# First expert layer: another order of the next group's row norm, gate and coefficient transposes and of the context's quantisation

### Which function is being tuned?

```python
h = layernorm(x)
s = softmax(h @ gate_w.T)                        # 16 experts in 4 groups
c = s * (expert is in the best 2 groups, and in the best 4 of those)
a = silu(h @ w1[e]) * (h @ w3[e])                # INTER = 128, for each expert e
x = x + tanh(g) * (sum_e c[:, e] * (a @ w2[e]) + shared(h))   # shared: inner width 256, as 2 more experts
...
# the next attention quantises its inputs, the context among them, per token:
scale = 127 / max(abs(rms_norm(ctx)))
cq = clip(round(rms_norm(ctx) * scale), -128, 127) / scale
```

### What was edited?

In the first group, the splits of the remaining ten weights (w 8 to w 17) move from the experts 0 to 9 to the experts 2 to 11. In all groups the context's quantisation moves from the experts 2, 3, 4, 5 to 5, 6, 8, 9; the row norm from 5, 6, 7 to 0, 1, 4; the two transposes from 8 to 7 and the gate logits from 9 to 8; the five gate steps from 10 to 14 to 9 to 13. The coefficient transposes stay at 15 and the split of the next group's rows at 16. In the last group the four steps that quantise x move from 8 to 11 to 10 to 13. On the queue engine, the first two spread coefficient pairs are waited for before the last weights are loaded.

```diff
         for e in range(NE0):
-            if part == "first" and AHEAD + e < NE0:
-                order.append(("w", AHEAD + e))
+            if part == "first" and 2 <= e < 2 + NE0 - AHEAD:
+                order.append(("w", AHEAD + e - 2))
             order += hidden(e + 3)
-            if 2 <= e < 6:
-                order.append(("qc", e - 2))
-            if 5 <= e < 5 + len(dve):
-                order.append(dve[e - 5])
+            if e in (5, 6, 8, 9):
+                order.append(("qc", (5, 6, 8, 9).index(e)))
+            if e in (0, 1, 4):
+                order.append(dve[(0, 1, 4).index(e)])
+            if 10 <= e < 7 + len(dve):
+                order.append(dve[e - 7])
+            if e == 7:
+                order += pe[0:2]
             if e == 8:
-                order += pe[0:2]
-            if e == 9:
                 order += pe[2:]
-            if following == 1 and 10 <= e < 10 + GATES[1]:
-                order.append(("gate", e - 10))
+            if following == 1 and 9 <= e < 9 + GATES[1]:
+                order.append(("gate", e - 9))
             if following == 1 and e == 10 + GATES[1]:
                 order.append(("ct",))
...
                 spread_pair(0, 0)
                 spread_pair(0, 1)
+                sp.wait_ge(spread_in[0], 16)
+                sp.wait_ge(spread_in[1], 16)
             sp.wait_ge(d_full, st.d("wo", GB - 1) + 1)
```

More of the change, by code:

```diff
@@ L764, in _ @@
                         spread_pair(i, two)
-                        if two == 4 and i + 1 < NG:
+                        if two == 7 and i + 1 < NG:
                             sp.wait_ge(cq_read, i + 1)
```

### Where does the old version spend its time?

How to read it: one execution, slowest core, us unless ns; L and a number is a source line. 1 busy time by engine, 2 the same in 40 slices (tenths; PEclk the granted TensorE clock), 3 DMA queues, 4 the chain that set the end, 5 groups by cost and what they waited for, 6 DMA issues and landing times.

```text
span 1549.5 us, 30602 instructions
## 1 busy us (share of the span) xinstructions
PE 1337.2 (86%) x11514; PEld 1123.8 (73%) x11538; DVE 935.4 (60%) x2077; ACT 580.1 (37%) x1043; POOL 478.5 (31%) x553
## 2 busy tenths in 40 slices
PE   5899999998769989899886776589998889987997
PEld 4677787877658878778665654368887677766997
DVE  5763828377485665567468765856565355543774
ACT  3261624326333232322254542125552265542222
POOL 0260524328362322323425542311110031110332
PEclk9899999999889999999877866899998999996998
DMA  5100000020310112111310000000000000000000
GB/s 197 55 2 1 15 0 14 1 89 1 123 65 27 48 55 69 54 47 63 113 60 2 1 1 1 0 1 16 27 14 1 0 15 15 14 1 1 14 14 28
DMA packets 20412, 48.88 MB, mean 32 GB/s; under 512 B 4760, under 2 KB 11680, under 8 KB 19040
## 3 DMA queue, kind: packets, MB, share of 16 engines
q1 hardware_dynamic: 20320, 47.64, 8.8%
HBM read 45.40 MB, written 2.23 MB: 31 GB/s over the span
## 4 chain that ended last, share of the span: by engine, by line
PE 36%; issue 32%; DVE 14%; POOLq 5%; POOL 5%; ACT 3%; DVEq 3%; DMA 1%; SPq 0%; ACTq 0%
PE s_pair L970 6%; PE d_bank L970 6%; PE a_bank L970 5%; PE t_pair L970 3%; PE t_pair L1249 2%; PE s_pair L1249 2%; PE s_pair L1089 2%; POOLq L928 2%; PE d_bank L1089 2%; DVE work_q L1880 1%; DVE xn L1704 1%; POOLq L828 1%; PE t_pair L1133 1%; DVE work_k L1889 1%; PE s_pair L1125 1%
## 5 line engine op out<-in xcount | busy, mean ns | idle before, releaser
L1779 DVE TENSOR_REDUCE cmxs<-s_pair 128x8 f32<-128x1024 f32 x96 | 117.2, 1220 | 66.9 <-PE s_pair L1125 65.6
L1133 PE MATMUL t_pair<-work_q,work_k 32*128 32x128 f32 x1536 | 154.6, 320 | 0.0
L1125 PE MATMUL s_pair<-work_k,work_q 32*128 32x256 f32 x768 | 118.7, 430 | 35.5 <-DVE cmxs L1779 18.6
L842 POOL TENSOR_TENSOR work_k_r<-work_k,work_k_r 128x512 fp32r<-128x512 f32 x56 | 74.3, 1327 | 187.7 <-ACT work_k_r L1516 187.7
L1133 PEld LDWEIGHTS t_pair<-work_q,work_k 32*128 32x128 f32 x1536 | 129.6, 207 | 2.3
L1125 PEld LDWEIGHTS s_pair<-work_k,work_q 32*128 32x128 f32 x768 | 76.9, 204 | 51.4 <-issue 36.4
L821 POOL TENSOR_TENSOR rstds<-nv,minus_half 128x4 f32<-128x4 f32 x31 | 33.2, 1069 | 256.8 <-DVE nv L1690 256.7
L871 POOL TENSOR_TENSOR prob<-prob,rden 128x512 f32<-128x512 f32 x64 | 66.5, 1039 | 97.3 <-DVE rden L1796 96.7
L1516 ACT ACTIVATE work_k_r<-work_k 128x512 fp32r<-128x512 f32 x56 | 35.4, 632 | 162.3 <-DVE work_k L1889 135.2
L1130 PE MATMUL t_pair<-c_hi 12*128 12x128 bf16 x768 | 89.8, 230 | 1.8 <-ACT c_hi L1440 1.6
L906 POOL TENSOR_TENSOR c_hi<-cmxs,ones 128x16 bf16<-128x16 f32 x48 | 10.8, 225 | 201.8 <-DVE cmxs L1779 201.5
(11 more groups left out here) (543 smaller groups left out, 4279.5 us busy)
## 6 DMA issues: line engine op xcount, KB each, us to landing
x_hi<-coef_rows SPq DMA_DIRECT2D x16, 512.0 KB, 3.8
c_hi<-coef_rows SPq DMA_DIRECT2D x16, 512.0 KB, 3.9
ctxT<-in_ctxT SPq DMA_DIRECT2D x12, 512.0 KB, 3.5
w_ffn<-in_w SPq DMA_DIRECT2D x3, 1024.0 KB, 9.2
w_ffn<-in_w SPq DMA_DIRECT2D x1, 2304.0 KB, 8.3
work_v<-in_ctx SPq DMA_DIRECT2D x4, 512.0 KB, 4.1
w_ffn<-in_we SPq DMA_DIRECT2D x1, 2048.0 KB
out<-x SPq DMA_DIRECT2D x4, 512.0 KB, 2.9
```

What stands on the lines that cost most here:

```text
L842: pool.tensor_tensor(act_lo[e % 4], act0[:, e % 2, :], act_hi[e % 4].bitcast(F32), ALU.subtract).then_inc(act_split, 1)
L1125: mm_s = pe.matmul(s_pair[:, e, f * 256:(f + 1) * 256].rearrange("p (e k) -> p e k", e=2), qT[strip(r), f, seq], kTm[strip(r), f, :, seq], ...
L1133: mm_t = pe.matmul(t_pair[:, e, m * P:(m + 1) * P], kTm[strip(r), f, m % 2, seq_t], qT[strip(r), f, seq_t], start=False, stop=True)
L1779: dve.tensor_reduce(cmxs[:, j // 2 % 2, 2 * (j % 2):2 * (j % 2) + 2, :], s_pair[:, :, :].rearrange("p e (m k) -> p e m k", m=4), AX.X, ALU.max
```

### How fast was the old version?

| | |
|---|---|
| median of 3 runs | 1547.59 us (1544.02 to 1547.7) |
| profiled execution, its own time | 1551.23 us |
| its span | 1549.5 us |
| TensorE busy, share of the span | 1337.2 us, 86% |
| VectorE busy | 935.4 us, 60% |
| ScalarE busy | 580.1 us, 37% |
| GpSimd busy | 478.5 us, 31% |
| mean granted TensorE clock | 0.913 of full speed |

### What was expected?

The prediction took TensorE to bound this stretch. It summed 21.8 (xn waits) + 9 (coefficient waits) + 6 (clock) - 6 - 2 (new waits) = 28.8 us, plus up to 2 us from spreads, giving 1518 us, range 1504 to 1536.

### Did it help?

New time over old: 0.9879, so faster.

The changed kernel takes 1529.6 us (median of 4 runs, 1520.02 to 1532.57) against 1547.4 us before (4 runs, 1544.02 to 1547.7). The ratio is 0.9879, 95% interval [0.9833, 0.9925]: 17.8 us less. The profiled execution took 1532.57 us, its span is 1530.8 us.

A forecast was written before the change was run, and what follows sets the result against it.

The forecast's parts named there:

- the forecast's sum: Whole kernel: 21.8 + 9 + 6 - 6 - 2 = 28.8 us saved, plus up to 2 us from spreads.
- The forecast took these waits to vanish: Transposes of the next group's normed rows: TensorE's 21.8 us of xn waits vanish with the row norm three experts ahead.
- up to 2 us: Transfer queues: up to 2 us gained from spreads that no longer share the queues with the last weights.
- the gates move one expert (some 4 us) ahead, more than each 3.5 us wait: I count 9 of 10.5 us: Coefficient transposes in the layer: earlier gates remove 9 us of TensorE's three coefficient waits, 10.5 us in all.
- about 6 us again, perhaps 2 us in the other groups: First group: VectorE falls about 10 us behind, TensorE waits about 6 us; other groups perhaps 2 us.
- The clock term: TensorE in the layer: with shorter waits the granted clock comes back, worth 6 us in all.
- The feared way to the slow side: First group: late weight splits chain TensorE to VectorE, stops lower the clock, 40 us lost, 1556 us; held unlikely (slower: 0.03).
- VectorE's operations in the first group to be stretched: First group, experts 8 to 12: VectorE's operations run stretched, 3.39 us for four scalings, adding to its backlog.

### Why the prediction held, and which of its terms did not

The kernel became 17.8 us faster, 1547.4 to 1529.6 us, where 1518 us was forecast, with a range of 1504 to 1536 us. In the profiled executions the layer itself became 20.6 us shorter, 356.8 to 336.1 us, where the forecast's sum was 28.8 us.

**The main cause: VectorE no longer does the next group's row norm behind the context's quantisation; the other parts of the change pay only together with that.** Before, TensorE waited three times, 21.8 us in all, for the normed rows of the next group. The forecast took these waits to vanish, and they did. Shown by putting back: the whole change with the row norm alone put back takes 1555.36 us, ratio 1.0038 [1.0014, 1.0061], with 26.5 us of these waits. Shown by parts, on the kernel before: the row norm alone moved gives a ratio of only 0.9972 [0.9955, 0.9989] and a layer 4.7 us shorter; the load of the next group's context alone moved behind the last pair of spread coefficients gives 1.0004 [0.9985, 1.0023] and the same layer; both together give 0.9914 [0.9889, 0.9939] and 9.5 us. So the load's place gives nothing without the early norm, and with it the norm pays three times as much. The other 11.2 us of the layer's 20.6 came with the remaining parts. What the whole change takes with only the load left in its old place was not tried.

**What the forecast did not see** is why the norm alone pays so little. It spoke of the spread coefficients only as sharing the transfer queues with the last weights, for "up to 2 us". That gave nothing: VectorE's first product with them starts 6.04 us after the group's split in both kernels. What mattered in that queue was its order. The context load waits for the quantisation, and the coefficients of the next experts stand behind it. With the row norm early and the load left in place, VectorE stood 14.4 us for those coefficients, against 3.4 us before, and TensorE got 13.2 us of new waits for ScalarE's silu output; with the load moved too, VectorE's 14.4 us went to nothing and TensorE's 13.2 us to 6.8 us. Those 6.8 us lie in the first group and are VectorE's backlog: the expert's product stands behind the quantisation's four scalings of 3.35 us, and ScalarE and then TensorE wait for it. In the whole change, where the quantisation stands later, only 1.3 us of such waits are left.

**The step that failed: "the gates move one expert (some 4 us) ahead, more than each 3.5 us wait: I count 9 of 10.5 us".** The coefficient waits in the layer rose from 10.5 to 13.0 us, 11.5 us off. Logits and gates do stand one expert earlier, and TensorE did gain that expert: in the second group it came for the coefficients 28.5 us after the start of its logits, 24.3 us before the change, 4.2 us more. But the coefficients took 4.0 us longer as well, 31.9 against 27.9 us, and in the first group 8.7 us longer, 36.1 against 27.4 us. The end of the quantisation now stands right ahead of the gate steps, and from 553.6 to 576.0 us of the second group VectorE has no gap over 0.32 us. With some 4 us of quantisation work a group left out of the whole change, the coefficients were ready 2.6, 2.2 and 2.4 us sooner and the waits fell to 7.4 us. With the quantisation put back to experts 2 to 5 and the rest of the change kept, the waits even fell to 2.8 us, but the kernel was no faster for it (the layer 335.5 against 336.1 us): the first group's waits for ScalarE came back, and in the second group TensorE, at a lower granted clock, merely came later, after 31.7 us. The forecast had counted the same backlog once, as a wait of 8 us elsewhere ("about 6 us again, perhaps 2 us in the other groups"), and had at the same time taken the gates to be on time. Apart from the coefficient waits only 1.3 us of new wait came. So the cost side was 3.8 us (2.5 and 1.3), and the gain of 9 us did not come.

**The clock term was too large.** Forecast were 6 us. What is left of the layer's gain after its waits is 2.6 us: 21.8 - 2.5 - 1.3 + 2.6 = 20.6 us. TensorE's own busy time in the layer fell by about as much, 323.0 to 320.2 us, for the same 1818 instructions. By groups the rest is 1.4 and 1.1 us in the second and third, 0.9 us in the fourth (where TensorE ran five instructions fewer between the marks, at a granted clock of 1.00 in both kernels, so that this is work counted elsewhere) and -0.8 us in the first: 98.8 - 89.8 = 9.0 us there, against 13.9 us of wait gone and 2.8 and 1.3 us come. In the first group nothing was regained: the granted clock fell to 0.80 and 0.86 of full speed in the two stretches of 5 us from 455.9 us on, and to 0.50 behind the 6.1 us wait for coefficients. The first of these falls is not tied to the new 1.3 us wait, which ended at 452.9 us: TensorE's products ran at full pace (0.39 us each) behind it, and at 0.63 us only from 459 to 462 us.

**The feared way to the slow side** was that later weight splits would tie TensorE to VectorE through the first group. In the profile this shows at most as that 1.3 us wait for ScalarE, and the first group gained most, 9.0 us. Parts are named with less certainty here. Row norm and context load moved give a layer of 347.3 us, the whole change 336.1 us. The 11.2 us between them come from earlier transposes and gates, later quantisation, later splits, the later quantisation of x in the last group and the queue's waits before the last weights together, 6.1 us of them in the first group. Of these only the quantisation's place was tried by itself: with it put back the layer took 335.5 us, 0.7 us less. What the splits' place is worth was not tried. In time of the whole kernel the two ratios, 0.9914 and 0.9879, have overlapping intervals; with the quantisation put back the ratio is 0.985 [0.9824, 0.9877], clear of 0.9914 [0.9889, 0.9939], so that the other parts together do carry a gain beside the norm and the load.

**The forecast took VectorE's operations in the first group to be stretched, and they are.** The four scalings of the quantisation take 3.39 us in the first group and 2.42 us in the second, in the changed kernel. A single scaling takes 0.40 us at the least and 1.44 us at the most. In the first group GpSimd runs two instructions of 1.30 and 1.35 us over the four (its split of a product and of a weight), in the second only the first of these. The Trainium skill, "SBUF — State Buffer", section "SBUF: two separate sides", says that GpSimd and those VectorE instructions that use the port pair shared with it hold that pair as an exclusive lock, and that the loser is blocked for a whole instruction. The trace agrees as far as the durations go: one scaling is about 1 us longer for each GpSimd instruction beside the four. No run here took the splits away.

### What carries over to other kernels?

Before moving a stage ahead on one engine, write down what the issuing queue does around it: a transfer that waits for the stage's neighbour holds back every transfer behind it, and a move that pays 0.9% with the queue reordered pays 0.3% without. A stage placed earlier in an order is not earlier in time if its engine has no gap ahead of it, so count the work between the last gap and the result, not the places. Charge a backlog where the next consumer stands, once, and not as a separate wait beside a promised gain.

### What did the runs show of the hardware?

The clock of TensorE can cost several us in code that nobody touched. Phase 0 is the same in both kernels, and its end, in the changed kernel's profile and then in that of before, reads:

```profile
365.00:370.00 5.00, 4.53 (x33) 3.77 (x33) 2.60 (x6) 3.22 (x8) 3.00 (x3) 0.68 0.00 0
370.00:375.00 5.00, 5.00 (x21) 3.93 (x20) 2.28 (x5) 2.40 (x5) 2.48 (x3) 0.50 0.00 0
375.00:380.00 5.00, 5.00 (x30) 4.34 (x30) 2.04 (x4) 2.20 (x4) 3.77 (x4) 0.50 0.02 5
```

```profile
365.00:370.00 5.00, 4.75 (x45) 3.96 (x46) 2.60 (x6) 3.44 (x8) 2.54 (x3) 1.00 0.00 0
370.00:375.00 5.00, 5.00 (x47) 4.22 (x47) 4.19 (x8) 4.18 (x9) 4.26 (x5) 1.00 0.02 5
375.00:380.00 5.00, 4.16 (x42) 3.50 (x40) 2.94 (x8) 3.12 (x8) 4.64 (x5) 1.00 0.00 0
```

In the first the granted clock is 0.50, the 1.2 GHz level, for the 10 us from 370 to 380 us, with TensorE busy throughout; in the second it stays at 1.00. The longest wait of TensorE from 300 to 385 us was 1.7 us in both. VectorE's same instruction stands at 367.03 us before and 366.35 us in the changed kernel ahead of the stretch, and at 376.61 and 382.07 us behind it, so this is the 5.4 us by which the layer starts later. Such falls may be a part of why single runs of the changed kernel lie up to 12.55 us apart (1520.02 to 1532.57), and they are why the layer was compared by its own marks. The Trainium skill, "TensorE: Matmul & The Clock Gate", section "What's actually happening", says that the throttled state is the default and that activity lifts it. The 0.50 behind the changed kernel's 6.1 us wait agrees with that. The stretch from 370 to 380 us, at 0.50 while the engine was busy for 5.00 of 5 us, shows that busy time in the profile alone does not tell which level is granted. What brings such a fall stays open. Several falls without a long wait ahead of them came 1 to 3 us behind TensorE's gate logits (16 products of 128x16): this one, the one at 459 us, and those behind the logits at 540.48 and 624.13 us with the quantisation put back. But the logits at 363.75 us in the kernel before, and those at 544.16 us in the changed kernel, were followed by a granted clock of 1.00, in the latter until 570 us.

Short waits can be free of this cost: with some 4 us of quantisation work a group left out, the second and third group, whose coefficient waits were 1.3 and 1.0 us, ran at a mean granted clock of 1.00, while with the whole change, at 3.5 and 3.4 us, they ran at 0.97. TensorE's busy time in the layer was 315.2 against 320.2 us, in one profiled execution of each.
